# The first rows ahead in the load queue, constant products on TensorE before them, query rows turned first, and the last row scales on GpSimd, in an eight-core transformer block

### What is the reference?

```python
mod = (silu(c) @ wmod).reshape(4, 6, 1, -1)          # sa, ca, ga, sb, cb, gb
h = layernorm(x) * (1 + ca) + sa
k, v, q = split(h @ w_in.T)                           # K, V, Q of 256 columns each
bias[h, i, j] = sum_k amp[h, k] * exp(-|sharp[h, k]| * (off[h, k] - (i - j))**2)   # 16 bumps a head
x = x + ga * softmax(q @ k.T / 4 + bias) @ v
h = layernorm(x) * (1 + cb) + sb
x = x + gb * fp4(silu(fp4(h) @ fp4(w_gate).T) * (fp4(h) @ fp4(w_up).T)) @ fp4(w_down).T
```

### What does the change do?

The load queue begins with X's chunk 0 in two halves, and `small` (offsets, amplitudes, identity matrices) follows. TensorE starts with 16 products of a constant tile, whose result is not read. VectorE starts with the statistics of chunk 0, in two halves, and makes the negated sharpness while ScalarE takes the root; the squared differences of the first four bumps go to GpSimd. ScalarE's twelve `Square` operations are split into five after the first root and seven after the second. Chunk 0's rows are turned for the queries first, tile by tile as they are normalised, then for keys and values, and are modulated in these two parts. The statistics of chunks 2 and 3 are taken between the first query units, their scales are made on GpSimd ahead of unit 3, and chunks 2 and 3 are normalised at the beginnings of rounds 1 and 2 (before: chunk 2 ahead of the loop, chunk 3 in round 1). Most of the GpSimd chain is cut here.

```diff
--- before.py
+++ after.py
@@ -150,7 +150,7 @@

             sp.dma_start(sum_tab[:, h % 2, :], bass.AP(g_scr, h * G2, [[1, P], [1, TW]])).then_inc(s_tab[h % 2], 16)

-        def ln_statistics(dve, link, t0, t1, s_var, s_sqrt, turn):
+        def ln_statistics(dve, link, t0, t1, s_var, s_sqrt, turn, between):

             even, odd = ln_stat[:, t0:t1, 0:3], ln_stat[:, t0:t1, 3:6]
             msum, mdif, sq, m2, var = (ln_tmp[:, k, t0:t1] for k in range(5))
@@ -162,6 +162,8 @@
             nc.vector.scalar_tensor_tensor(out=var, in0=sq, scalar=0.25, in1=m2,
                                            op0=ALU.mult, op1=ALU.add).then_inc(s_var, 1)

+            if between:
+                between()
             dve.wait_ge(s_sqrt, turn)
             link(nc.vector.reciprocal(rstd[:, t0:t1], mdif))
             link(nc.vector.scalar_tensor_tensor(out=nmr[:, t0:t1], in0=msum, scalar=-0.5, in1=rstd[:, t0:t1],
@@ -178,6 +180,7 @@
             gval = sb("gval", [P, GW], fp32)
             glo = sb("glo", [P, GW], fp32)
             gpart = sb("gpart", [P, 2, GW], fp16)
+            halves = sb("halves", [P, 2 * TPC], fp32)
             hn = sb("hn", [P, 2, TPC, D], fp32)
             hT = sb("hT", [P, 2, FC, 2, CH], fp32)
             part = sb("part", [P, 2 * FC, PARTS, CH], fp16)
@@ -214,20 +217,22 @@
             s_qk, s_hi, s_rest, s_mid, s_lo = (sem(n) for n in ("s_qk", "s_hi", "s_rest", "s_mid", "s_lo"))
             s_part = [sem(f"s_part{i}") for i in range(2 * FC)]

-            ln_groups = [(0, 1), (1, 2), (2, NCK)]
-            assert NCK > 2
+            s_x0a, s_tpf, s_hTq, s_warm, s_rows1, s_scales1 = (sem(n) for n in ("s_x0a", "s_tpf", "s_hTq", "s_warm", "s_rows1", "s_scales1"))
+            assert NCK == 4 and NC == 2

             def first_sync(sp):
-                def load_x(g):
-                    sp.dma_start(X[:, g * TPC:(g + 1) * TPC, :],
-                                 x_in[g * CH:(g + 1) * CH, :].rearrange("(t p) d -> p t d", p=P)).then_inc(s_x[g], 16)
+                def load_x(g, k0=0, k1=TPC, done=None):
+                    t0, t1 = g * TPC + k0, g * TPC + k1
+                    sp.dma_start(X[:, t0:t1, :],
+                                 x_in[t0 * P:t1 * P, :].rearrange("(t p) d -> p t d", p=P)).then_inc(done or s_x[g], 16)

                 def load_wmod(lo, hi, done):
                     sp.dma_start(wmod_sb[:, :, lo * D:hi * D],
                                  wmod[:, lo * D:hi * D].rearrange("(f p) n -> p f n", p=P)).then_inc(done, 16)

+                load_x(0, 0, TPC // 2, s_x0a)
+                load_x(0, TPC // 2, TPC)
                 sp.dma_start(small[:], small_in[:, :]).then_inc(s_small, 16)
-                load_x(0)
                 load_wmod(0, 2, s_wmod01)
                 sp.dma_start(winT[:], w_inT.rearrange("(f p) e -> p f e", p=P)).then_inc(s_win, 16)
                 for g in range(1, NCK):
@@ -272,10 +277,44 @@
             def first_gpsimd(pool):
                 nc.gpsimd.memset(k_st[:, :, :], SHIFT_SCALE).then_inc(s_scale, 1)
                 nc.gpsimd.memset(v_st[:, :, :, HD:HD + 1], 1.0)
+                nc.gpsimd.memset(halves[:], -0.5).then_inc(s_scales1, 1)
+                pool.wait_ge(s_small, 16)
+                nc.gpsimd.tensor_tensor(bump[:, 0:KD, :], offs[:, 0:KD].unsqueeze(2).broadcast_to((P, KD, GW)),
+                                        rel.unsqueeze(1).broadcast_to((P, KD, GW)), ALU.subtract).then_inc(s_scales1, 1)
+                pool.wait_ge(s_scales1, 2)
+                nc.gpsimd.tensor_tensor(bump[:, 0:KD, :], bump[:, 0:KD, :], bump[:, 0:KD, :], ALU.mult).then_inc(s_sqk, 1)
+
+                def scales_of_last_chunks():
+                    t0, t1 = NC * TPC, NCK * TPC
+                    even, odd = ln_stat[:, t0:t1, 0:3], ln_stat[:, t0:t1, 3:6]
+                    msum, root, sq, m2, var = (ln_tmp[:, k, t0:t1] for k in range(5))
+                    count = [2]
+
+                    def link(ins):
+                        count[0] += 1
+                        ins.then_inc(s_scales1, 1)
+                        pool.wait_ge(s_scales1, count[0])
+                    pool.wait_ge(s_bn, NCK)
+                    link(nc.gpsimd.tensor_tensor(msum, even[:, :, 1], odd[:, :, 1], ALU.add))
...
+                    link(nc.gpsimd.tensor_tensor(root, var, halves[:, :], ALU.pow))
...
+                    link(nc.gpsimd.tensor_tensor(sq, msum, rstd[:, t0:t1], ALU.mult))
+                    nc.gpsimd.tensor_single_scalar(nmr[:, t0:t1], sq, -0.5, ALU.mult).then_inc(s_rows1, 1)

                 for g in range(NCK):
                     for j, m in enumerate(chunk_units[g]):
                         n = first_unit[g] + j
+                        if n == 3:
+                            scales_of_last_chunks()
                         pool.wait_ge(s_hi, n + 1)
                         nc.gpsimd.tensor_single_scalar(part[:, slot_of(g, m), SMALL(m), :], part[:, slot_of(g, m), 0, :], 1.0 / QK_SCALE,
                                                        ALU.mult).then_inc(s_lo, 1)
@@ -284,14 +323,15 @@
                 act.wait_ge(s_small, 16)
                 nc.scalar.activation(c_act[:], c_raw, ACT.Silu).then_inc(s_silu, 1)

-                for k in range(KD, KG):
-                    nc.scalar.activation(bump[:, k, :], rel, ACT.Square, bias=offs[:, k:k + 1],
-                                         scale=-1.0).then_inc(s_sqa, 1)
-
-                def root(n):
-
-                    act.wait_ge(s_var, n + 1)
-                    t0, t1 = (g * TPC for g in ln_groups[n])
+                def squares(k0, k1):
+                    for k in range(k0, k1):
+                        nc.scalar.activation(bump[:, k, :], rel, ACT.Square, bias=offs[:, k:k + 1],
+                                             scale=-1.0).then_inc(s_sqa, 1)
+
+                def root(g):
+
+                    act.wait_ge(s_var, g + 1)
+                    t0, t1 = g * TPC, (g + 1) * TPC
                     nc.scalar.activation(ln_tmp[:, 1, t0:t1], ln_tmp[:, 4, t0:t1], ACT.Sqrt).then_inc(s_sqrt, 1)

                 def bumps(k0, k1):
@@ -305,10 +345,21 @@
                         nc.scalar.activation(bump[:, k, :], bump[:, k, :], ACT.Exp,
                                              scale=nsh[:, k:k + 1]).then_inc(s_gexp, 1)

+                def modulate_rows(r):
+
+                    if r == 0:
+                        act.wait_ge(s_tpf, 1)
+                        act.wait_ge(s_col, 1)
+                    else:
+                        act.wait_ge(s_tp, 1)
+                    for f in range(FC):
+                        last = nc.scalar.activation(hT[:, 0, f, r, :], pT[f][:, r, :], ACT.Identity,
+                                                    bias=mod_col[:, 0, f:f + 1], scale=mod_col[:, 1, f:f + 1])
+                    last.then_inc(s_hTq if r == 0 else s_hT, 1)
+
                 def modulate(g):

                     act.wait_ge(s_tp, g + 1)
-                    act.wait_ge(s_col, 1)
                     after(act, s_v, g - 1)
                     lo = 0 if g < NC else 1
                     for f in range(FC):
@@ -329,9 +380,11 @@
                                   QK_SCALE).then_inc(s_mid, 1)

                 root(0)
+                squares(KD, KD + 5)
+                modulate_rows(0)
+                modulate_rows(1)
                 root(1)
-                modulate(0)
-                root(2)
+                squares(KD + 5, KG)
                 for g in range(NCK):
                     units = chunk_units[g]
                     for j in range(len(units) + 1):
@@ -369,26 +422,28 @@

             def first_vector(dve):
                 link = chain(dve, s_chain1)
-                dve.wait_ge(s_small, 16)
-
-                link(nc.vector.tensor_single_scalar(nsh[:], sharp, -1.0, ALU.mult))
-                nc.vector.tensor_tensor(nsh[:], sharp, nsh[:], ALU.min).then_inc(s_neg, 1)
-                link(nc.vector.tensor_tensor(bump[:, 0:KD, :], offs[:, 0:KD].unsqueeze(2).broadcast_to((P, KD, GW)),
-                                             rel.unsqueeze(1).broadcast_to((P, KD, GW)), ALU.subtract))
-                nc.vector.tensor_tensor(bump[:, 0:KD, :], bump[:, 0:KD, :], bump[:, 0:KD, :], ALU.mult).then_inc(s_sqk, 1)
-                dve.wait_ge(s_silu, 1)
-                nc.vector.tensor_copy(c_rep[:], c_act[:].unsqueeze(2).broadcast_to((P, FC, P))).then_inc(s_rep, 1)
-
-                def statistics(n):
-                    g0, g1 = ln_groups[n]
-                    for g in range(g0, g1):
-                        dve.wait_ge(s_x[g], 16)
-                        for k in range(TPC):
-                            t = g * TPC + k
-                            last = nc.vector.bn_stats(ln_stat[:, t, :], X[:, t, :])
-                        last.then_inc(s_bn, 1)
-                    dve.wait_ge(s_bn, g1)
-                    ln_statistics(dve, link, g0 * TPC, g1 * TPC, s_var, s_sqrt, n + 1)
```

(82 more changed lines are left out.)

### Where does the old version spend its time?

How to read it: one execution, slowest core, us unless ns; L and a number is a source line. 1 busy time by engine, 2 the same in 40 slices (tenths; PEclk the granted TensorE clock), 3 DMA queues, 4 the chain that set the end, 5 groups by cost and what they waited for, 6 DMA issues and landing times.

```text
span 534.9 us, 18992 instructions; the slowest of 8 cores (530.2 to 534.9 us)
## 1 busy us (share of the span) xinstructions
PE 496.9 (93%) x7842; PEld 211.7 (40%) x7842; DVE 466.1 (87%) x1358; ACT 357.1 (67%) x730; POOL 230.4 (43%) x454
## 2 busy tenths in 40 slices
PE   2799696999999999999999999999999999799995
PEld 2566342333333333333333333333333333355553
DVE  5858669999999999999999999999999666989984
ACT  6298400888888888888878888888888775122220
POOL 4045401454465776567775732333233324642100
PEclk9899968899999999999999999999999999899998
DMA  8833857113335143341442413423331000000000
GB/s 251 268 122 125 206 159 136 48 47 120 103 77 145 50 118 117 79 133 52 113 133 64 133 50 118 142 65 118 106 91 33 3 2 1 0 10 21 10 21 20
DMA packets 22743, 48.27 MB, mean 90 GB/s; under 512 B 4768, under 2 KB 14336, under 8 KB 22656
## 3 DMA queue, kind: packets, MB, share of 16 engines
q1 hardware_dynamic: 20608, 46.90, 30.6%
q0 software_dynamic: 2048, 0.15, 0.3%
HBM read 40.92 MB, written 5.96 MB: 88 GB/s over the span
## 4 chain that ended last, share of the span: by engine, by line
PE 74%; DVE 13%; ACT 4%; DMA 3%; POOL 3%; issue 2%; SPq 0%; DVEq 0%; POOLq 0%; ACTq 0%
PE p_acc L759 23%; PE p_log L747 15%; PE p_log L738 14%; PE p_max L729 9%; PE p_log L773 4%; PE p_max L875 3%; DVE part_out L1037 2%; DMA k_scr<-part 2%; PE pv L450 1%; PE p_acc L882 1%; DMA q_st<-q_scr 1%; ACT bump L305 1%; DVE f_raw L1167 1%; DVE f_raw L1174 1%; DVE f_raw L1176 1%
## 5 line engine op out<-in xcount | busy, mean ns | idle before, releaser
L1037 DVE CUSTOM_DVE_ANT_0 part_out<-p_max,sum_tab 128x512 bf16<-128x512 f32 x512 | 323.5, 687 | 24.1 <-PE p_max L729 23.8
L968 ACT ACTIVATE probs<-p_log 128x512 f32<-128x512 f32 x512 | 265.7, 603 | 65.9 <-PE p_log L747 65.3
L729 PE MATMUL p_max<-k_st,q_st 48*32 48x512 f16 x2048 | 182.9, 389 | 7.0 <-DMA q_st<-q_scr 4.6
L738 PE MATMUL p_log<-q_st,k_st 50*32 50x512 f16 x2048 | 160.1, 382 | 2.2 <-DVE p_acc L1088 2.2
L747 PE MATMUL p_log<-bias_win,pick 64*32 64x512 f16 x2048 | 159.0, 380 | 0.0
L759 PE MATMUL p_acc<-probs,v_st 128*17 128x512 f32 x1024 | 135.2, 598 | 0.0
L738 PEld LDWEIGHTS p_log<-q_st,k_st 50*32 50x32 f16 x2048 | 43.9, 91 | 120.3 <-ACT probs L968 104.1
L729 PEld LDWEIGHTS p_max<-k_st,q_st 48*32 48x32 f16 x2048 | 51.3, 91 | 59.5 <-DVE part_max L1037 39.3
L1221 POOL DMA_DIRECT2D q_st<-shiftT x64 | 37.1, 580 | 77.6 <-ACT shiftT L948 77.4
L747 PEld LDWEIGHTS p_log<-bias_win,pick 64*32 64x32 f16 x2048 | 51.9, 93 | 19.4 <-issue 0.2
L1228 POOL TENSOR_SCALAR neg_max<-row_max 128x4 f32<-128x4 f32 x32 | 7.1, 223 | 88.8 <-DVE row_max L1045 88.6
(11 more groups left out here) (148 smaller groups left out, 552.1 us busy)
## 6 DMA issues: line engine op xcount, KB each, us to landing
bias_win<-g_scr SPq DMA_DIRECT2D x64, 190.0 KB, 3.0
sum_tab<-g_scr SPq DMA_DIRECT2D x16, 736.0 KB, 4.4
k_st<-k_scr SPq DMA_DIRECT2D x30, 192.0 KB, 3.8
k_scr<-part SPq DMA_DIRECT2D x8, 384.0 KB, 4.3
q_st<-q_scr SPq DMA_DIRECT2D x32, 96.0 KB, 3.6
X<-in_x SPq DMA_DIRECT2D x4, 512.0 KB, 11.6
q_scr<-part SPq DMA_DIRECT2D x4, 384.0 KB, 2.9
f_raw<-in_w_gu SPq DMA_DIRECT2D x1, 1408.0 KB, 15.7
```

Source lines behind the costliest of these rows:

```text
L729: last = nc.tensor.matmul(p_max[lo:lo + COLS, n % MAX_SLOTS, :], q_st[side:side + STACK, b, at + lo:at + lo + COLS], k_st[side:side + STAC ...
L738: nc.tensor.matmul(p_log[lo:lo + COLS, bank_of(i, POS_LOG[kt]), :], k_st[side:side + rows, stack(i), kt * P + lo:kt * P + lo + COLS], q_st ...
L968: nc.scalar.activation(probs[:, kt, :], p_log[:, bank_of(i, POS_LOG[kt]), :], ACT.Exp).then_inc(s_prob, 1)
L1037: nc.vector.tensor_tensor_reduce(out=part_out[:, slot, :], in0=p_max[:, slot, :], in1=sum_tab[:, buf(s), at:at + CH], scale=1.0, scalar=-3 ...
```

### How long did it take before?

| what | value |
|---|---|
| median of 3 runs | 537.62 us (536.43 to 537.75) |
| time of the profiled execution | 537.02 us |
| its span, slowest core | 534.9 us (cores 530.2 to 534.9) |
| TensorE busy, share of the span | 496.9 us, 93% |
| VectorE busy | 466.1 us, 87% |
| ScalarE busy | 357.1 us, 67% |
| GpSimd busy | 230.4 us, 43% |
| first key product of the attention stage (`L729`) | 66.68 us |

### What was expected?

First-stage waits, at the start through VectorE, then nearly always busy ScalarE, were to set attention's start: 5.0 us gained less 1.6 us given back is 3.4 us, so 537.62 - 3.4 = 534.2 us, range 531.5 to 536.6 us.

### Did it help?

Run time went up by 2.4%.

The changed kernel takes 550.6 us (median of 5 runs, 549.63 to 550.81) against 537.22 us for the kernel before (median of 5 runs): a ratio of 1.0242, with a 95% interval of 1.0226 to 1.0259. It is slower by 13.4 us.

A forecast was written before the change was run, and what follows sets the result against it.

The forecast's parts named there:

- The attention stage itself is left as it was, so I expect it to pass a shift on one for one.: Attention stage: unchanged by the diff, so any earlier start from the first stage was to shorten the kernel equally.
- Attention was to start 3.4 us earlier (5.0 us gained, 1.6 us given back).: First stage into attention: third query copy 5.0 us earlier, less 1.6 us for the last chunk's normalising, leaves 3.4 us.
- The bump operations, 1.68 and 1.76 us, leave VectorE.: Start of kernel, VectorE: first rows' statistics no longer wait behind two bump operations; first query copy could come up to 6 us earlier.
- Seven squares, 3.6 us, in front of the first query copy.: ScalarE, first stage: seven squares behind the second root delay the first query copy, put at 21.0 us, 4.4 us earlier.
- the third copy: ScalarE, first stage: third query copy, before at 32.92 us, comes 5.0 us earlier, including some 0.6 us from TensorE.
- The last chunk's normalising, 1.6 us in front of a residual.: VectorE queue: normalising directly ahead of the residual at 52.20 us, whose copy the key store awaits, costs about 1.6 us.
- The strongest way to the other side.: Round 1: late GpSimd scales make TensorE and ScalarE wait some 4 us more; 539.8 us; slower overall had 0.08.

### Why was the prediction wrong?

**The main cause, which the prediction did not have.** The kernel got 13.4 us slower because six of eight cores ran TensorE at a granted clock of 0.81, between its two levels (0.50, which is 1.2 GHz, and 1.00, 2.4 GHz), for about 160 us, from 23 us on; in the profiled execution before, no core did. In one execution the six cores took 546.1 to 548.8 us and the two that stayed at full clock 533.9 and 536.3 us. With chunk 0's rows turned for queries and keys together again, and the GpSimd scales made early, and all else of the change kept, no core fell, and the kernel took 538.17 us, 1.0012 times before (0.9998 to 1.0026). So the fall accounts for nearly all of the loss, and what remains of the change gains nothing that can be measured.

**"The attention stage itself is left as it was, so I expect it to pass a shift on one for one."** This step failed. Its instructions were the same, but from 100 to 176 us a core at 0.81 did 1430 products where one at full clock did 1607, worth 8.4 us in that stretch alone. The prediction priced the first stage by its own waits and never asked what the first stage does to the clock of the next.

**Attention was to start 3.4 us earlier (5.0 us gained, 1.6 us given back).** This failed as well, and not only by the clock: its first key product came at 66.97 us on the slowest core (before 66.68 us), and at 68.2 and 68.3 us on the two cores at full clock, where before the eight cores had 62.8 to 66.7 us.

**What sets it up.** Two parts do, each alone enough while the rest of the change is kept. Turning the query rows first puts the long float32 products straight behind turned rows, just as the clock is back from half (19.7 us on the slowest core, products from 19.31 us): 0.81 from 23 us. The late GpSimd scales leave TensorE waiting about 2 us near 40 us; with the query and key rows turned together, its clock fell to half there on six cores and came back at 44.9 to 47.0 us, about when the next products began or in their middle, and then all eight cores went to 0.81 at 50.9 to 52.0 us: 554.51 us. With the scales made early, and the query rows still turned first, the kernel took 547.46 us. In the kernel before, the clock came back in the middle of the first products on seven of eight cores (25.6 us on the slowest, whose products ran from 21.88 to 27.2 us), and no fall followed. That is not what decides, as the clock came back in the middle of the products on two of the cores that fell with the late scales alone (47.0 us, products from 45.3 to 49.8 us). Nor does the sequence decide by itself: cores 6 and 7 of the changed kernel went through both sequences and never fell. The Trainium skill, "TensorE: Matmul & The Clock Gate", section "Seeing it yourself", describes a peak-current limit that takes a die to 13/16 of the clock once three of its cores run dense products. The 0.81 agrees. That a die falls as a whole does not, as cores 4 and 5 fell and cores 6 and 7 of the same die (cores 4 to 7) did not; nor is the condition enough here, as in the kernel before TensorE was busy for 353.2 to 356.2 of the 358 us from 99 to 457 us on all eight cores, at 1.00, and none fell. That this is the limit at work is argued and not shown, and what in the sequence trips it stays open: with 12 constant products put into the kernel before, between the turned rows and the query products, the clock stayed up, the query products ran at full clock, and no core fell.

**The bump operations, 1.68 and 1.76 us, leave VectorE.** They did, and it gained nothing: moved to GpSimd they took 2.75 and 2.76 us, and two VectorE operations beside them, `nsh` and `nmr`, took 2.61 and 2.50 us, where before each took under 0.2 us. On the one core where both began after the GpSimd operations had ended, they took 0.18 and 0.16 us. The first rows were normalised at 13.61 us, before at 13.05 us. The Trainium skill's "GPSIMD Engine Reference", section "1. Specifications", says that GpSimd shares its SBUF interfaces with VectorE and that VectorE instructions with two SBUF inputs contend for them; the trace agrees, `nsh` and `nmr` being of that kind.

**Seven squares, 3.6 us, in front of the first query copy.** The size was right (3.64 us), and with all squares put ahead of the turned rows the third copy came 0.8 to 3.2 us sooner, core by core. The copy itself was put at 21.0 us and came at 24.53 us, because the second root stood behind the turning of the key rows at half clock and ran at 20.89 us. The third copy gained 1.9 us between the slowest cores (0.6 to 3.7 us core by core) and not 5.0 us.

**The last chunk's normalising, 1.6 us in front of a residual.** It stood there as said, with 1.38 us, and the residual came at 54.35 us (before 52.20 us). But on the slowest core it was not what the residual waited for: the residual began 0.41 us after it, behind a ScalarE copy that had waited for TensorE's product at 0.81. On core 6, at full clock, the residual followed the normalising (1.76 us) directly.

**The strongest way to the other side.** The late GpSimd scales were named, with some 4 us of waiting and 539.8 us as the end. That sum counts the 1.6 us twice: 534.2 us holds it already, and 4 us more give 538.2 us. The wait was real, 1.90 us on TensorE, but it was priced as a wait. Its real price was the clock: with the rows turned together again and the late scales left in, the kernel took 554.51 us.

### What carries over to other kernels?

When a change moves TensorE's work earlier or opens a short wait in it, read the granted clock of every core in the stage that follows, and not only the waits of the stage that was changed; here late row scales, a wait of 2.37 us on TensorE, cost 16 us (554.51 against 538.17 us). Compare cores within one execution: cores that run the same program at another granted clock separate the clock from everything else. An operation that leaves one engine for another is not gone if the two engines then hold each other up, so look at the duration of its small neighbours (here 2.61 and 2.50 us for two of under 0.2 us).

### What did the runs show of the hardware?

- A fall to 0.81 that began in the first stage lasted 158 to 163 us, from its first to its last record, on every core that showed it, in all seven kernels that had one, and then ended while TensorE stayed busy (259 of the 260 us from 190 to 450 us, at 1.00, in the changed kernel). The Trainium skill, "TensorE: Matmul & The Clock Gate", section "Seeing it yourself", says of its current limit that it is held while the load lasts; the measurement differs.
- It does not follow a core's own clock alone. With the query and key rows turned together and the scales late, cores 1 and 3 had been at 1.00 since 24.1 and 19.8 us, without a fall near 42 us, and went to 0.81 at 50.9 and 51.0 us, together with cores 0 and 2 (51.1 and 51.2 us), whose clock had come back at 45.5 us. Neighbours went together: in every kernel cores 0 and 1, 2 and 3, 4 and 5, 6 and 7 fell about 0.2 us apart, or neither fell.
- Sixteen constant products at the head kept nothing up: the clock was back at half between 9.5 and 11.8 us on all cores, and on the slowest core the first rows were turned at half clock from 14.16 us.
